# Vision tower with a routed expert layer: 24 of 44 expert tiles are worked on between the steps of the last image group

## The chip, the cores and the metric

The kernel runs on one core of a Trainium2 chip. The metric is the device time of one execution in microseconds (us); lower is better. Engines are called by the names of the profile: PE (TensorE, matmul) with its weight loads PEld, DVE (VectorE), ACT (ScalarE), POOL (GpSimd), SP (SyncE, which issues DMAs here).

## What is computed

64 images of 3x176x208 pixels become 143 patches of 16x16 each, and with two class tokens 145 tokens of 128 numbers an image, 9280 tokens in all. The reference, cut to its layers (`ln` is a layer norm):

```python
h = concat(cls, patch_embed(x)) + pos
h = h + fast_weight_attention(ln(h))        # 8 heads, one inner gradient step per image
h = h + silu(wave_features(ln(h)))          # rounded sine and cosine of 64 waves
h = h + ln(y + causal_attention(y)) with y = ln(h)
t = ln(y4 + attention(y4) @ Wo) with y4 = ln(h)           # 8 heads, 16 wide
probs = softmax(t @ gate_W + gate_b); e = argmax(probs); gw = max(probs)
h = h + gw * (gelu(t @ W1[e] + b1[e]) @ W2[e] + b2[e])    # 8 experts, 128 -> 512 -> 128
```

Everything is float32. The change concerns the last line: each token goes through the one expert (of 8) that its gate picks.

## The kernel before, in words

**Groups.** The images are worked on in 16 groups (`CHUNKS`) of four images, 580 tokens each (`T`; five blocks of 116). The program is a hand-made software pipeline. `body(i)` works on several groups at once: `front` (first attention) of group i+1, `trig_step` (wave features) of group i, `back` and `back_end` (both later attentions) of group i-1, and `route` (gate and placing of the rows) of group i-2. Each engine has its own copy of `body`, with 32 ticks (`TICKS`); in each tick the engine issues its own part of those stages, in the order in which they are written. Engines meet only through semaphores (`need`). Every queue is in order: what stands behind a waiting instruction waits too.

**The end of the pipeline.** `body(15)` has `trig` of group 15, `back` of 14 and `route` of 13. `body(16)` has only `back` and `back_end` of group 15 (the last group) and `route` of 14. `body(17)` has only `route` of 15. In these two bodies the steps of one group follow one another, each waiting for the one before. In `back` (line 1406) the ticks that matter are 1 (`x3T`, transposes), 2 (`q3`, `k3`), 3 and 4 (scores, values), 7 (ACT's exp, line 1159), 8 (DVE's sum and division), 9 (`pTa`, line 1441), 10 (`oT`), 11 (`o3`, norm), 12 (`h3`: line 850 waits with `need_routed` until the rows of the group before have left the `rows` buffer), 13, 14 (`x4T`), 16 to 18 (`q4`, `k4`, `v4`) and 23 to 31 (`s4`, maxima on DVE, line 865). `back_end` (line 1544) has the attention of four images, then `o4` (line 1559), `onT` and `wo` (line 1568). Then DVE has `y4_stats` and `t_out`, POOL the `ln` "5" between them (line 516). `route` has tick 4 (`tT`), 6 (`gate`, line 1531), 7 (ACT's exp), 8 (DVE), 9 (`rank`, line 1537, then DVE up to `run`, line 956). POOL then scatters the rows (t, h3, weight, token number) of the group into the DRAM buffer `expert_rows` by indirect DMA, one region for each expert (line 584, five a group).

**Padding.** Once the last group but one is placed, SP writes 56 blocks of 128 padding rows behind the rows of each expert (line 446), so that its last tile reads nothing undefined; POOL's last scatter waits for them (line 581).

**Tiles.** After group 15 is routed, DVE works out for 44 tiles of 256 rows (`TILES`) which expert and start each has (lines 1008 to 1038). Then comes the tail, one tile after another, in eight sets of tile buffers (`TB`):

- SP loads the first weights W1, b1 and the rows (`load_tile`, lines 458 to 462), ACT's queue loads W2 and b2 (`load_second`, lines 1256 and 1258);
- PE turns the rows (line 1640), DVE copies them out (`tile_in`, line 1045), PE makes four hidden blocks in four PSUM banks (`hidden`, line 1629), ACT applies gelu (line 1247), PE makes the product (`product`, line 1620), DVE adds b2, weight and residual (`tile_end`, lines 1054 and 1059);
- POOL scatters the result to the output with two indirect DMAs (`store_tile`, line 632). There are four output buffers (`OB`); `tile_in` waits before line 1048 for the store of the tile four before it.

On PE one round is `hidden` of tile k-1, the transposes of tile k, `product` of tile k-2.

Of the kernel before, what the change touches and what calls it, by code (L numbers as in the profile page):

```python
# [26 lines left out]
ALU = mybir.AluOpType  # L27
# [44 lines left out]
TB = 8  # L72
NOWHERE = 16384
# [56 lines left out]
def vit_tower(nc, x, cls_tok, tok_W, tok_b, tok_cls, tok_pos, W_phi, b_phi, W_e, b_e, W_g, g_bias, W_psi, b_psi,  # L130
# [3 lines left out]
    with ExitStack() as ctx:  # L134
# [3 lines left out]
        def sem(name):  # L138
# [9 lines left out]
        patch_w = sb("patch_w", [2 * C * PS, PS // 2, D])  # L148
# [51 lines left out]
        h1_tok = sb("h1_tok", [TT, NT, D])  # L200
        h1_hold = sb("h1_hold", [TT, NT, D])
# [23 lines left out]
              for b in range(2)]  # L225
# [44 lines left out]
        trig_all = trig_buf[:, :, :, :, :].rearrange("p s a j k -> p (s a j k)")  # L270
        places = [trig_all[:, TILE_WORDS * b:TILE_WORDS * b + TILE_WORDS] for b in range(5)]
        places += [trig_w[:, TILE_WORDS * b:TILE_WORDS * b + TILE_WORDS] for b in range(2)]
        places += [qk_room[:, 0:TILE_WORDS]]
        tail_w = [p[:, 0:2 * FF] for p in places]
        tail_rows = [p[:, 1024:1024 + 2 * ROW].rearrange("p (a c) -> p a c", a=2) for p in places]
        tail_b2 = [p[:, 1024 + 2 * ROW:1024 + 2 * ROW + D] for p in places]
        tail_b1 = [p[:, 1152 + 2 * ROW:1152 + 2 * ROW + FC] for p in places]
        tail_tT = [wnew[:, 2 * b:2 * b + 2].rearrange("p a d -> p (a d)") for b in range(2)]
        tail_hid = [attn_flat[:, 1024 * b:1024 * b + 1024].rearrange("p (f k) -> p f k", f=FC) for b in range(2)]
        tail_out = [attn_flat[:, 2048 + MT * b:2048 + MT * b + MT].rearrange("p (a d) -> p a d", a=2) for b in range(OB)]  # L280
# [115 lines left out]
        def _(sp):  # L396
# [45 lines left out]
            sp.wait_ge(padded_at, 1)  # L442
            for e in range(E):
                start = sp.value_load(pad_start[0:1, e:e + 1], min_val=0, max_val=E * REGION - 128 * PADS)
                for u in range(PADS):
                    sp.dma_start(expert_rows[bass.ds(start + 128 * u, 128)], pad_rows[:, :]).then_inc(padded, 16)

            def load_tile(k, b, first):

                if not first:  # L450
# [4 lines left out]
                start = sp.value_load(where_i[0:1, of_tile(k), 0:1].rearrange("p a b -> p (a b)"), min_val=0, max_val=E * REGION)  # L455
                e = sp.value_load(where_i[0:1, of_tile(k), 1:2].rearrange("p a b -> p (a b)"), min_val=0, max_val=E - 1)
                loaded = tile_loaded[b]
                sp.dma_start(tail_w[b][:, 0:FF], W1[bass.ds(e, 1)].rearrange("e d f -> d (e f)")).then_inc(loaded, 16)
                sp.dma_start(tail_b1[b], b1_cols[bass.ds(e, 1)].rearrange("e p k -> p (e k)")).then_inc(loaded, 16)
                if first and k == 0:  # L460
                    sp.wait_ge(routed, 80 * CHUNKS)
                sp.dma_start(tail_rows[b], expert_rows[bass.ds(start, MT)].rearrange("(a p) c -> p a c", a=2)
                             ).then_inc(loaded, 16)

            sp.wait_ge(scratch_set, 48)
            sp.wait_ge(tile_at, 2)
            take_waits(sp, sp_waited)
            for b in range(TB):
                load_tile(b, b, True)
            with sp.Fori(1, TILES // TB) as i:  # L470
                for b in range(TB):
                    load_tile(TB * i + b, b, False)
            for b in range(TILES % TB):
                load_tile(TILES - TILES % TB + b, b, False)
# [4 lines left out]
        def _(pool):  # L479
# [113 lines left out]
            def body(i, embeds=True, fronts=True, trigs=True, backs=True, routes=True):  # L593
                for tick in range(TICKS):
# [1092 lines left out]
```

## Time and profile before

| | us |
|---|---|
| median of 3 runs (lowest, highest) | 2957.78 (2953.19, 2971.46) |
| profiled execution, its own time | 2960.66 |
| span of that execution in the trace | 2958.9 |
| PE busy | 2155.6 (73%) |
| DVE busy | 2092.8 (71%) |
| ACT busy | 1671.7 (56%) |
| POOL busy | 701.4 (24%) |
| mean granted PE clock (1 is 2.4 GHz, 0.5 is 1.2 GHz) | 0.797 |

The span runs from the first to the last instruction; 1.8 us of the execution's own time lie around it. In a row of the timeline the first number is the start, the second the length in us, and the bracket the idle time of the engine before it and what ended it.

### The profile page before, as it was taken

How to read it: one execution, taken by the hardware profiler on the slowest of the kernel's cores; microseconds unless marked ns; L12 is line 12 of the kernel's file. 1: busy time of each engine (PE TensorE's matmuls, PEld its weight loads, DVE VectorE, ACT ScalarE, POOL GpSimd, SP SyncE). 2: the span in 40 equal slices, each digit the busy share in tenths (PEclk: the TensorE clock that was granted, in tenths of full speed). 3: DMA queues.
4: the chain of work that ended last, by engine and by line, in shares of the span. 5: the costliest groups of instructions: out<-in, count | busy, mean ns of one | idle time of the engine just before them, and what ended most of it. 6: DMA issues, size and time to landing. Idle time of an engine off the chain costs nothing.

```text
span 2958.9 us, 56080 instructions
## 1 busy us (share of the span) xinstructions
PE 2155.6 (73%) x20869; PEld 1428.0 (48%) x20869; DVE 2092.8 (71%) x4229; ACT 1671.7 (56%) x1521; POOL 701.4 (24%) x547
## 2 busy tenths in 40 slices
PE   3577777777877787777776777777777766755698
PEld 3434454545454444545453545454544534343587
DVE  2578878786868786877868786878786876532233
ACT  0275666575757475666666565757475666612243
POOL 1112131222213130413121222223130302020245
PEclk6687878796878787788879797978787876855799
DMA  7503030303121120303030303121120000021675
GB/s 94 69 13 48 13 43 3 49 10 41 17 38 21 22 36 13 45 13 46 7 48 6 49 10 40 18 38 21 22 36 1 10 1 9 1 75 35 188 240 156
DMA packets 166493, 121.73 MB, mean 41 GB/s; under 512 B 40343, under 2 KB 157015, under 8 KB 166224
## 3 DMA queue, kind: packets, MB, share of 16 engines
q1 hardware_dynamic: 122256, 88.94, 19.2%
q10 hardware_dynamic: 29632, 14.62, 1.9%
q0 software_dynamic: 14336, 14.46, 1.8%
q8 instruction: 183, 3.00, 0.5%
q14 instruction: 86, 0.70, 0.1%
HBM read 95.64 MB, written 23.02 MB: 40 GB/s over the span
## 4 chain that ended last, share of the span: by engine, by line
PE 38%; DVE 24%; issue 14%; ACT 11%; POOL 7%; DMA 4%; SPq 1%; DVEq 0%; POOLq 0%; ACTq 0%
DVE kbuf L798 6%; PE psum L1330 6%; PE psum L1395 6%; ACT trig_buf L1130 6%; PE psum L1504 5%; PE psum L1518 4%; POOL rstd L519 3%; DVE m L865 3%; ACT trig_buf L1197 3%; DMA out_dram<-attn_room,tail_ids 3%; DVE bn L726 2%; DVE kbuf L806 2%; PE psum L1315 2%; DVE x_room L739 2%; PE psum L1350 1%
## 5 line engine op out<-in xcount | busy, mean ns | idle before, releaser
L1130 ACT ACTIVATE trig_buf<-kbuf 128x2320 f32<-128x2320 int16 x512 | 1067.8, 2135 | 124.4 <-PE psum L1395 91.8
L1395 PE MATMUL psum<-trig_buf,trig_w 128*32 128x290 f32 x8192 | 694.6, 466 | 131.5 <-ACT trig_buf L1130 125.7
L798 DVE TENSOR_SCALAR kbuf<-x2T,lut_s,lut_b 128x580 int16<-128x580 f32 x1024 | 620.5, 667 | 6.9 <-ACT x2T L1093 6.9
L1395 PEld LDWEIGHTS psum<-trig_buf,trig_w 128*32 128x32 f32 x8192 | 238.8, 120 | 445.5 <-ACT trig_buf L1130 229.0
L808 DVE TENSOR_SCALAR kbuf<-kbuf 128x4640 int16<-128x4640 int16 x256 | 354.5, 1385 | 8.8
L1330 PE MATMUL psum<-packed,patch_w 96*128 96x143 f32 x1024 | 213.6, 387 | 89.1 <-POOL packed L543 81.5
L516 POOL TENSOR_SCALAR ve<-mv 116x5 f32<-116x5 f32 x80 | 29.6, 370 | 945.1 <-DVE mv L731 945.1
L1330 PEld LDWEIGHTS psum<-packed,patch_w 96*128 96x128 f32 x1024 | 201.2, 279 | 103.7 <-POOL packed L543 83.2
L1197 ACT ACTIVATE trig_buf<-psum 73x1160 f32<-73x1160 f32 (+1 forms) x128 | 145.0, 1133 | 183.2 <-PE psum L1504 183.0
L865 DVE TENSOR_REDUCE m<-psum 73x8 f32<-73x1160 f32 (+1 forms) x128 | 173.6, 1356 | 90.5 <-PE psum L1486 90.5
L1504 PE MATMUL psum<-qk_room 32*73 32x145 f32 (+1 forms) x2048 | 148.4, 431 | 113.0 <-ACT trig_buf L1197 109.9
L806 DVE TENSOR_SCALAR kbuf<-kbuf 128x2320 int16<-128x2320 int16 x256 | 202.9, 792 | 4.1
L557 POOL TENSOR_TENSOR h_tok<-h_hold,h_tok 116x640 f32<-116x640 f32 x16 | 27.4, 1711 | 733.1 <-ACT h_tok L1138 733.1
L584 POOL DMA_INDIRECT expert_rows<-rows,row_index x80 | 142.5, 1781 | 231.2 <-issue 141.6
L1504 PEld LDWEIGHTS psum<-qk_room 32*73 32x73 f32 (+1 forms) x2048 | 96.0, 210 | 163.4 <-ACT trig_buf L1197 130.1
L543 POOL COPY packed<-patches 96x1144 f32<-96x1144 f32 x64 | 144.6, 2261 | 92.3 <-DMA patches<-in_x_dram 47.5
L878 DVE RECIPROCAL r<-psum 116x40 f32<-116x40 f32 x16 | 6.5, 408 | 207.6 <-PE psum L1559 207.6
L1518 PE MATMUL psum<-trig_buf,v 73*32 73x145 f32 (+1 forms) x2048 | 134.5, 438 | 20.9 <-ACT trig_buf L1197 20.9
L1092 ACT ACTIVATE xT<-psum 128x464 f32<-128x464 f32 x32 | 17.9, 558 | 224.9 <-PE psum L1315 224.9
L519 POOL TENSOR_TENSOR rstd<-ve,minus_half 116x5 f32<-116x5 f32 x80 | 134.6, 1683 | 6.7
L1491 PE MATMUL psum<-ident,m 73*128 73x73 f32 (+1 forms) x128 | 37.0, 289 | 127.3 <-DVE m L865 125.8
L1518 PEld LDWEIGHTS psum<-trig_buf,v 73*32 73x32 f32 (+1 forms) x2048 | 86.6, 163 | 61.0 <-ACT trig_buf L1197 27.9
(299 smaller groups left out, 3454.9 us busy)
## 6 DMA issues: line engine op xcount, KB each, us to landing
patches<-in_x_dram SPq DMA_DIRECT2D x192, 143.0 KB, 4.3
patches<-in_x_dram SPq DMA_DIRECT2D x192, 142.3 KB, 5.9
expert_rows<-pad_rows SPq DMA_DIRECT2D x58, 129.0 KB, 3.0
trig_buf<-expert_rows SPq DMA_DIRECT2D x29, 258.0 KB
trig_buf<-in_L_ffn_W_dram ACTq DMA_DIRECT2D x29, 256.0 KB
trig_buf<-in_L_ffn_W_dram SPq DMA_DIRECT2D x29, 256.0 KB
trig_w<-expert_rows SPq DMA_DIRECT2D x10, 258.0 KB
trig_w<-in_L_ffn_W_dram ACTq DMA_DIRECT2D x10, 256.0 KB, 4.0
```

The lines of the kernel that those rows point to most:

```text
L519: nc.gpsimd.tensor_tensor(rstd[name][:, :], ve[name][:, :], minus_half[:, :], ALU.pow).then_inc(sem_out, 1)
L543: nc.gpsimd.tensor_copy(packed[:, m % 2].rearrange("p k (w h) -> p k w h", w=PW), patches[:, m % 2].rearrange("p w (h k t) -> p k w h t", ...
L798: i = v.tensor_scalar(kbuf[:, b, 1, j], x2T[:, :], lut_s[:, n:n + 1], lut_b[:, n:n + 1], ALU.mult, ALU.add)
L806: v.tensor_scalar(kbuf[:, b, 0], kbuf[:, b, 1], float(LUT // 4), None, ALU.add).then_inc(t_dve, 1)
L808: v.tensor_scalar(kbuf[:, b], kbuf[:, b], LUT - 1, None, ALU.bitwise_and).then_inc(t_dve, 1)
L865: v.tensor_reduce(m4[0:n, r % 2, :].rearrange("p (j e) -> p j e", j=NJ)[:, :, HD:HD + 2], bk[0:n, :, 0:2 * N].rearrange("p j (g k) -> p j ...
L1130: a.activation(trig_buf[:, g % 2, cs], kbuf[:, g % KB, cs], ACT.Sin, bias=MINUS_PI, scale=FROM_LUT).then_inc(t_act, 1)
L1197: a.activation(p4[i % 2][0:n, t].rearrange("p j g k -> p j (g k)"), bk[0:n, :, 0:2 * N], ACT.Exp, scale=float(HD) ** -0.5).then_inc(b_act, 1)
L1330: i = mm(fr[:, m // 2, NPATCH * (m % 2):NPATCH * (m % 2) + NPATCH], patch_w[:, k], packed[:, m % 2, k], start=(k == 0), stop=(k == PS // 2 ...
L1395: i = mm(acc_ps[32 * j:32 * j + 32, half, 0:HALF], trig_w[:, at:at + 32], trig_buf[:, g % 2, cs, j, HALF * half:HALF * half + HALF], start ...
L1504: k = mm(bk[0:n, j, N * g:N * g + N], k4T[rows_j, g, at + k0:at + k0 + n], q4T[rows_j, g, at:at + N], start=True, stop=True)
L1518: last = mm(acc_ps[32 * j:32 * j + 32, i % 2, N * g:N * g + N], v4[0:n, t, i, NJ * g + j], p4[i % 2][0:n, t, j, g], start=(t == 0), stop=( ...
```

## The change

24 tiles (`EARLY`, the number of full tiles that the first 14 groups are sure to give, however the tokens fall) are worked on inside `body(16)` and `body(17)`; 20 tiles stay in the tail. A step k is one round on each engine: on PE `hidden(k-1)`, the transposes of tile k and `product(k-2)`; on ACT `gelu(k-1)` and the load of W2 for tile k+5 (from tile 8 on); on DVE `tile_in(k)` and `tile_end(k-2)`; on POOL `store_tile(k-2)`. Steps 0 to 15 stand at the end of 16 ticks of `body(16)`, 16 and 17 in `back_end` (behind `o4` and behind `onT`), 18 to 21 in ticks 1, 3, 5 and 7 of `body(17)`, 22 to 25 in its tick 10, behind the routing of the last group. On POOL, steps 16 and 17 stand ahead of the `ln` "5".

The tiles are placed twice: at tick 31 of `body(15)` for 24 tiles, from the counts of groups 0 to 13, and at tick 9 of `body(17)` for the other 20. SP loads tiles 0 to 7 whole (W2 and b2 too) once `h2` of group 15 is done, and writes the padding behind the loads of tile 15. Early tiles have two PSUM banks for their hidden blocks instead of four, and one each for the transposes and for the product, so each of these waits for the eviction before it. The tile buffers lie in rooms that are free by then (patches, `x1`, `h1`, the second half of `trig_buf`), which is why several buffers become 128 partitions high. The tail is written out instead of looped.

```diff
+EARLY = -(-(T * (CHUNKS - 2) - E * (MT - 1)) // MT)
+STEPS_IN_TICKS = {2: 0, 3: 1, 4: 2, 6: 3, 7: 4, 8: 5, 10: 6, 11: 7, 12: 8, 14: 9, 15: 10, 16: 11, 18: 12, 19: 13, 20: 14, 21: 15}
+STEPS_IN_END = {"o4": 16, "onT": 17}
+STEPS_IN_ROUTE = {1: (18,), 3: (19,), 5: (20,), 7: (21,), 10: tuple(range(22, EARLY + 2))}
+PADS_AT = 16
...
+        def tile_hid_ps(k, f):
+            if k < EARLY:
+                return acc_ps[:, f % 2, 0:MT]
+            return (bk, acc_ps)[f // 2][:, f % 2, 0:MT]
...
 # SP, load_tile
+                if k == EARLY:
+                    sp.wait_ge(tile_at, 4)
...
+                if k == 0:
+                    sp.wait_ge(routed, 80 * (CHUNKS - 2))
...
+                if k == EARLY:
+                    sp.wait_ge(routed, 80 * CHUNKS)
...
+                if k < TB:
+                    sp.dma_start(tail_w2[b].rearrange("p (k d) -> p k d", k=FC),
+                                 W2[bass.ds(e, 1)].rearrange("e (k p) d -> p (e k) d", p=128)).then_inc(tile_w2[b], 16)
+                    sp.dma_start(tail_b2[b], b2[bass.ds(e, 1)].to_broadcast([128, D])).then_inc(tile_w2[b], 16)
...
+            need(sp, t_pe, TRIG_PE, "proj", CHUNKS - 1)
...
+            need(sp, t_pool, TRIG_POOL, "h2", CHUNKS - 1)
...
             sp.wait_ge(tile_at, 2)
...
+            for k in range(PADS_AT):
+                load_tile(k)
+            padding()
+            for k in range(PADS_AT, TILES):
+                load_tile(k)
...
 # POOL, body
+                    for k in steps.get(tick, ()):
+                        step(k)
...
+                for k in end_steps.values():
+                    step(k)
                 if backs:
                     ln(r_dve, ROUTE_DVE, "5", EPS, i - 1, r_pool, ROUTE_POOL)
...
 # DVE, body
+                    if places and tick == places[0]:
+                        placing(*places[1:])
+                    for k in steps.get(tick, ()):
+                        step(k)
...
                     softmax_end(i - 1)
+                    if end_steps:
+                        step(end_steps["o4"])
                     y4_stats(i - 1)
+                    if end_steps:
+                        step(end_steps["onT"])
...
+            body(CHUNKS - 1, fronts=False, places=(TICKS - 1, 0, EARLY, CHUNKS - 3))
+            body(CHUNKS, fronts=False, trigs=False, steps={t: (k,) for t, k in STEPS_IN_TICKS.items()},
+                 end_steps=STEPS_IN_END)
+            body(CHUNKS + 1, fronts=False, trigs=False, backs=False, steps=STEPS_IN_ROUTE,
+                 places=(RUN_TICK, EARLY, TILES, CHUNKS - 1))
...
 # ACT
+            def step(k):
+
+                if 1 <= k <= EARLY:
+                    gelu(k - 1)
+                if TB <= k + TB - 3 < EARLY:
+                    load_second(k + TB - 3)
...
+            for k in range(EARLY, EARLY + TB - 2):
+                load_second(k)
+            for k in range(EARLY, TILES):
+                gelu(k)
...
 # PE
+            def step(k):
+
+                if 1 <= k <= EARLY:
+                    hidden(k - 1)
+                if k < EARLY:
+                    turned(k)
+                if k >= 2:
+                    product(k - 2)
```

## Rows read from the trace of the kernel before

**Rows 1.** The page: the chain that ended last, shares of the span.
```profile
PE 38%; DVE 24%; issue 14%; ACT 11%; POOL 7%; DMA 4%; SPq 1%; DVEq 0%; POOLq 0%; ACTq 0%
```
**Rows 2.** Windows: busy time of each engine, granted clock, DMA share, GB/s by stage.
```profile
core 0: us, PE busy (x) PEld busy (x) DVE busy (x) ACT busy (x) POOL busy (x), PEclk, DMA share, GB/s
2484.00:2496.00 12.00, 12.00 (x75) 7.46 (x77) 9.14 (x20) 6.57 (x5) 6.20 (x3) 0.50 0.13 28
...
2605.60:2672.50 66.90, 35.23 (x143) 27.61 (x143) 19.01 (x67) 11.62 (x21) 13.34 (x11) 0.54 0.39 113
2672.50:2723.40 50.90, 30.38 (x392) 19.67 (x392) 12.32 (x10) 10.68 (x12) 0.00 (x0) 0.52 0.03 10
2723.40:2748.00 24.60, 12.16 (x52) 10.53 (x52) 9.25 (x41) 1.70 (x6) 1.42 (x2) 0.50 0.00 0
2748.00:2771.40 23.40, 0.00 (x0) 0.00 (x0) 5.00 (x22) 0.00 (x0) 6.42 (x5) 0.50 0.64 140
2771.40:2955.00 183.60, 171.33 (x1144) 156.07 (x1144) 66.18 (x220) 74.70 (x177) 85.14 (x88) 0.98 0.71 217
```
**Rows 3.** Timeline of the tail: the rounds of tiles 10 and 34, one tile's parts.
```profile
2810.53 0.42 DVE L1045 COPY wnew<-psum 128x256 f32<-128x256 f32 x1
...
2846.76 0.97 POOL L632 DMA_INDIRECT out_dram<-attn_room,tail_ids  x1 [0.31 <-issue]
...
2848.91 1.89 PE L1629 MATMUL psum<-wnew,trig_buf 128*128 128x256 f32 x8
...
2849.54 1.77 ACT L1247 ACTIVATE attn_room<-psum,trig_buf 128x256 f32<-128x256 f32 x4 [1.39 <-PE psum L1629]
...
2850.64 0.38 PE L1640 MATMUL psum<-ident,trig_buf 128*128 128x128 f32 x2
...
2850.85 1.95 PE L1620 MATMUL psum<-trig_buf,attn_room 128*128 128x128 f32 x16
...
2852.10 0.61 DVE L1059 SCALAR_TENSOR_TENSOR attn_room<-attn_room,trig_buf 128x128 f32<-128x128 f32 x2
...
2909.65 0.42 DVE L1045 COPY wnew<-psum 128x256 f32<-128x256 f32 x1
```
**Rows 4.** Timeline: the first two tiles of the tail, PE's hidden blocks.
```profile
2772.63 3.78 PE L1629 MATMUL psum<-wnew,trig_buf 128*128 128x256 f32 x8 [0.52 <-DVE wnew L1045]
...
2777.24 1.99 PE L1629 MATMUL psum<-wnew,trig_buf 128*128 128x256 f32 x8 [0.52 <-DVE wnew L1045]
```
**Rows 5.** Timeline of the last group's ticks 6 to 14, and the padding.
```profile
2621.28 2.10 PE L1531 MATMUL psum<-gate_w,pT 128*116 128x8 f32 x10 [0.80 <-ACT pT L1093]
...
2628.70 0.40 PE L1441 MATMUL psum<-ident,attn_room 73*73 73x73 f32 x1 [5.32 <-DVE attn_room L833]
...
2635.35 38.05 SPq L446 DMA_DIRECT2D expert_rows<-pad_rows  x56
...
2650.16 1.40 DVE L852 SCALAR_TENSOR_TENSOR rows<-y_tok,rstd_y,h_tok 116x128 f32<-116x128 f32 x5 [5.84 <-DMA expert_rows<-rows,row_index]
...
2656.42 1.23 PE L1315 MATMUL psum<-ident,x_tok 116*128 116x116 f32 x5 [16.08 <-DVE x_tok L739]
```
**Rows 6.** Timeline of the end of the last group, from `o4` to `run`.
```profile
2723.49 2.39 PE L1559 MATMUL psum<-ident,attn_room 128*116 128x128 f32 x10 [0.53 <-ACT attn_room L1188]
...
2734.49 0.24 POOL L516 TENSOR_SCALAR ve<-mv 116x5 f32<-116x5 f32 x1 [75.22 <-DVE mv L731]
...
2737.56 1.23 PE L1315 MATMUL psum<-ident,rows 116*128 116x116 f32 x5 [5.81 <-DVE rows L910]
...
2747.87 0.15 DVE L956 TENSOR_TENSOR run<-run,psum 128x8 f32<-128x8 f32 x1
```
**Rows 7.** Timeline between the routing and the tail.
```profile
2754.61 0.45 ACTq L1256 DMA_DIRECT2D trig_buf<-in_L_ffn_W_dram  x1
...
2771.62 1.28 ACT L1247 ACT_TABLE_LOAD   x1 [28.95 <-issue]
...
2773.89 0.47 ACT L1247 ACTIVATE attn_room<-psum,trig_buf 128x256 f32<-128x256 f32 x1 [0.99 <-PE psum L1629]
```

More of the change, by code:

```diff
@@ L267, in vit_tower @@
         odd_w = attn_flat[0:C * PS, 1024:1024 + PS // 2 * D]
[L270 to L275, printed above, removed]
@@ L440, in _, with padding, load_tile @@
                 body(i)
[L442 to L450, printed above, removed]
+            def padding():
+                sp.wait_ge(padded_at, 1)
+                take_waits(sp, sp_waited)
+                for e in range(E):
+                    start = sp.value_load(pad_start[0:1, e:e + 1], min_val=0, max_val=E * REGION - 128 * PADS)
+                    for u in range(PADS):
+                        sp.dma_start(expert_rows[bass.ds(start + 128 * u, 128)], pad_rows[:, :]).then_inc(padded, 16)
+            def load_tile(k):
+                b = k % TB
+                if k >= TB:
                     sp.wait_ge(tile_mm, k - TB + 1)
@@ L1225, in body @@
                         front(tick, i + 1)
+                    for k in steps.get(tick, ()):
+                        step(k)
                 if trigs:
@@ L1237, in _ @@
             body(CHUNKS - 1, fronts=False)
-            body(CHUNKS, fronts=False, trigs=False)
-            body(CHUNKS + 1, fronts=False, trigs=False, backs=False)
-            def gelu(k, b, first):
-                if not first:
-                    act.wait_ge(tile_mm, k - 1)
-                for f in range(FC):
-                    act.wait_ge(tile_hid, FC * k + f + 1)
-                    a.activation(tail_hid[b % 2][:, f], tile_hid_ps[f], ACT.Gelu_apprx_tanh,
-                                 bias=tail_b1[b][:, f:f + 1]).then_inc(tile_gelu, 1)
@@ L1589, in body @@
                         trig_step(tick, i)
+                    for k in steps.get(tick, ()):
+                        step(k)
                 def fill(k):
@@ L1645, in _ @@
-            for b in range(TB):
-                tile(b, b)
-            with pe.Fori(1, TILES // TB) as i:
-                for b in range(TB):
-                    tile(TB * i + b, b)
-            for b in range(TILES % TB):
-                tile(TILES - TILES % TB + b, b)
-            hidden(TILES - 1, (TILES - 1) % TB)
-            product(TILES - 2, (TILES - 2) % TB)
-            product(TILES - 1, (TILES - 1) % TB)
+            body(CHUNKS, embeds=False, fronts=False, trigs=False, steps={t: (k,) for t, k in STEPS_IN_TICKS.items()},
+                 end_steps=STEPS_IN_END)
@@ L1657 @@
+            body(CHUNKS + 1, embeds=False, fronts=False, trigs=False, backs=False, steps=STEPS_IN_ROUTE)
+            for k in range(EARLY, TILES):
+                if k > EARLY:
+                    hidden(k - 1)
+                turned(k)
+                if k >= EARLY + 2:
+                    product(k - 2)
+            hidden(TILES - 1)
+            product(TILES - 2)
+            product(TILES - 1)
 SU_DVE = 46
```

394 lines of the change are left out of this document (219 added, 175 removed).

## The prediction

> **What bounds the kernel now.** I read the page's chain first. It is spread over PE 38%, DVE 24%, ACT 11% and 14% of "issue" [rows 1]: no engine is the bound everywhere, so the change has to be priced by stage. The windows by stage come next [rows 2]. Up to 2605.6 us the groups overlap. From there the last group runs alone, one step waiting for the other. In its ticks PE is busy 35.2 of 66.9 us, in its attention 30.4 of 50.9, in its last part 12.2 of 24.6, all at a granted clock near 0.5; then come 23.4 us without any matmul. The tail is the opposite: PE is busy 171.3 of 183.6 us at a clock of 0.98 (2.4 GHz). So the tail is bound by PE, and ahead of it lie some 90 us of idle PE. The change moves PE work from the first kind of stage to the second. The timelines say what a tile costs and what the last group's chain waits for [rows 3 to 7].
>
> **What leaves the tail.** The copies of tiles 10 and 34 start at 2810.53 and 2909.65 [rows 3]: 24 tiles take 99.1 us, 4.13 each. The first and last tiles, which have their own pace, stay. Term: -99. It could be 94, if the stores and loads that set part of the pace in mid-tail weigh less in a short one, or 102.
>
> **What a step costs.** At 2.4 GHz PE needs 1.89 (hidden) + 0.38 (transposes) + 1.95 (product) = 4.2 us [rows 3]. Two PSUM banks instead of four make hidden blocks 3 and 4 wait for gelus 1 and 2 (four gelus take 1.77 us, the first starts 0.63 us after the matmul [rows 3]), some 0.2 us: 4.3 to 4.4. At 1.2 GHz the hidden part alone took 3.78 us against 1.99 a tile later [rows 4], so a step would be about 8. DVE's `tile_end` is 0.42 + 0.61 and a handover, 1.2 us; POOL's store of a tile 0.97 + 0.31 + 0.97, 2.3 us; ACT's eight W2 loads took from 2754.61 to 2771.6, 2.1 us each [rows 3, 7]. Beside four gelus that makes 3.9 us on ACT, just under PE's 4.3.
>
> **The chain of the last group with the steps in it.** Every queue is in order, so a step delays what stands behind it, except where PE idled anyway. I walk the queues between fixed points; "before" is the time between them in the trace.
>
> *Steps 0 to 2*, `x3T` (2605.6) to the end of the gate matmul (2621.28 + 2.10): before 17.8 us. Added on PE: transposes 0.4, `hidden(0)` and transposes 2.5 with 1.3 for ACT's gelu table, a full step 4.3: 8.5 us. Off go three waits of 0.8 [the first in rows 5] and some 3 us, as the group's own matmuls run at the higher clock once PE is filled: +3. With the clock low throughout 13.2 - 2.4: +11. I take +5, nearer the low end, because the tail's clock rose within its first tile [rows 4].
>
> *Steps 3 to 5*, gate to `pTa`: before 5.3 us [rows 5]. PE's step 3 takes 4.3; ACT has its gelus done at 2.8, issues a W2 load (4.9), loads the exp table (1.28 us a load [rows 7], 6.2), does both exps (1.4, 7.6) and loads gelu's again (8.9). PE's step 4 hangs on that gelu with two banks full from 5.3 to 9.3, and ends at 12.7. DVE closes that step (14.0), and only then has its tick 8 (4.3 us, from the exp to `pTa` in the trace): 18.3. So +13, and +1 for a clock that falls in PE's idle 4 us: +14 (10 to 18).
>
> The Trainium skill, "ScalarE: Activation LUTs", section "What ACT_TABLE_LOAD costs", puts a switch at 1283 ns of load plus about 1380 ns of drain. The row of this trace shows 1.28 us for the load, and here the load at 2771.62 follows at once on the DMA issue before it. Of six added switches about four lie on the path: by the page's figure the sum would be some 5.5 us higher.
>
> *Steps 6 to 8*, `pTa` to `x4T`: before 27.7 us, 16.1 of them idle PE, since `h3` waited for the rows' scatter (5.84 us) and then for norms [rows 5]. PE's 13 us of steps fit in. POOL's queue decides: store of tile 3, scatter (7.9 us, as before), store of tile 4, norm. The scatter lands earlier, because the 38 us of padding [rows 5] no longer share the DMA engines with it; I put `h3` at 18 us behind `pTa` against 21.5. Then DVE's step 8 and two stores on POOL stand ahead of the next norm (+5). Together +1.5 (-3 to +6).
>
> *Steps 9 to 15*, `x4T` (2656.4) to the first `s4` (2672.5): before 16.1 us with hardly a wait. Seven steps are 30.1, plus 2 until the clock has risen; off go 5 (`q4`, `k4`, `v4` at the higher clock, 10 us before) and 2 of waits: +25 (20 to 34). This is the dearest place: 3.6 us a step, nearly the tail's 4.1. The maxima and the attention up to `o4` hold no step: 0.
>
> *Steps 16 to 19*, end of `o4` (2723.49 + 2.39) to end of `tT` (2738.8): before 12.9 us [rows 6]. Step 16 begins at the low clock (7 us), `onT` follows at 7 instead of 1.3, step 17 ends at 12.1, `wo` at 13.4. DVE has its norm's first half until 17.3 and closes step 17 at 19.2. POOL, in order, stores tile 15 (21.7) before it does the `ln` "5" (23.2), which before started beside DVE's work. `t_out` ends at 24.7. PE's step 18 runs under that, but `hidden(18)` waits for a copy on DVE behind `t_out`: 25.2 to 29.3, then `tT`: 30. So +17 (13 to 24).
>
> *Steps 20 and 21*, `tT` to `run`: before 9.2 us [rows 6]. Step 20 (4.3) with 0.8 hidden, step 21 held by the table loads around the gate's exp, DVE's closing before its tick 8: 17.4 to 18, +9 (6 to 13).
>
> *Steps 22 to 25* and the second placing stand where PE had 23.4 us of nothing [rows 2]. PE's 15 us and DVE's 6 us of placing (5 before) fit. ACT's first six W2 loads now come after its last early gelu (about 13.5 us after `run`), 6 x 2.1 = 12.6 us: the first tail gelu at 26, as before (2773.89 - 2748.0 = 25.9 [rows 7]). 0 (-6 to +4).
>
> *What I cost at nothing:* the first placing (6 us of small DVE work at tick 31 of `body(15)`, where DVE next waits for `h2`; without that cover 1.5 us late, and the norm it delays has 30 us to spare); the loads of tiles 0 to 7 (about 6.5 MB at 217 GB/s [rows 2], 30 us, from 2570, wanted from 2609 on); the padding, which SP starts after about step 10 and ends 38 us later, while step 16 is over 70 us away. Without that cover step 16 would wait for its tile.
>
> **Sum.** 5 + 14 + 1.5 + 25 + 17 + 9 = 71.5; 3 for handovers that I left out; -99: -24.6 us. The profiled execution took 2960.66 (span 2958.9 and 1.8 around it): 2936. The median shown is 2.9 us lower, so on its scale 2933. That is my forecast.
>
> **Rivals.**
> *The clock stays low (0.13).* PE was granted 0.50 for 12 us in which it was busy throughout [rows 2], so filled time alone does not bring 2.4 GHz; and the last group's stages all ran near 0.5. Against it: the tail's clock rose within one tile of the same matmuls [rows 4]. Price: some 20 tiles' worth in steps 1 to 21 at 3.9 us more is 78; about 33 vanish where PE waits anyhow. Then +45 - 25: 2978, slower than before. It turns the sum once more than half of these steps run at 1.2 GHz. A page bears on it: "TensorE: Matmul & The Clock Gate", section "HAM oscillation — how this bites in real kernels", of the Trainium skill, says that idle stretches between bursts drop the clock each time, so that every burst starts slow.
> *The steps cost less than walked (0.22).* In my walk PE still idles some 35 us inside the stages that hold steps (before `h3`'s norm, in steps 4, 17 and 21). If half of that is not there, the range's low ends hold: -45, 2913. For it: each engine has slack beside PE. Against: in-order queues close a step on all engines before the next tick.
> *A step waits for its tile (0.07).* SP's queue holds 56 padding issues between tiles 15 and 16, 38 us [rows 5], and a row load at the tail's start took until 2771.4. If padding is issued later than I think, step 16 stands for some 15 us: 2948.
>
> **How the numbers follow.** The forecast has 0.58, with 2916 to 2955 as its own range. About 1% (29.6 us) is what a measurement of this kernel can tell from no change, so faster starts at 2928. The cheap rival lies below it; of the forecast's 0.58 about 0.2 do: faster 0.41. Slower (over 2987) is only the upper part of the clock rival and a bad end of several terms: 0.07. The rest, 0.52, is within 1%. The range from 2908 to 2963 leaves out the clock rival and a little below.
>
> **What would show it.** Right: tail of 20 tiles at 4.0 to 4.2 us each; granted clock of `x3T` to `s4` up from 0.54 to over 0.8; that stage 67 + 45 = 112 us, with the longest PE idle before `x4T`; `o4` to `run` 22.1 + 26 = 48 us; first tail gelu 26 us after `run`; padding ended before `o4`. Wrong: a clock under 0.65 there with hidden parts of 3.8 us; PE waiting at line 1640's successor for DMA inside `body(16)`; a tail much off 4.1 us a tile; a last group lengthened by under 55 or over 95 us.

## The result, and the profile after

The changed kernel takes 2935.31 us (median of 12 runs, 2926.01 to 2944.67) against 2957.83 for the one before (12 runs, 2953.14 to 2971.46): ratio 0.9921, 95% interval 0.9906 to 0.9935. That is 22.5 us, 0.8%: a gain clear of the noise, but within the 1% at which the prediction drew its line. It forecast 2933.

The profiled execution took 2933.7 us (span 2932.0). The page's chain is spread as before [rows 1], with less DMA in it:

```profile
PE 38%; DVE 24%; issue 13%; ACT 12%; POOL 7%; DMA 2%; SPq 1%; ACTq 1%; DVEq 0%; POOLq 0%
```

The windows answer to [rows 2]; they end at `pTa`, `x4T`, the first `s4`, the end of `o4`, `run` and the end:

```profile
core 0: us, PE busy (x) PEld busy (x) DVE busy (x) ACT busy (x) POOL busy (x), PEclk, DMA share, GB/s
2599.70:2639.30 39.60, 31.24 (x177) 25.47 (x177) 15.32 (x43) 17.81 (x33) 8.55 (x7) 0.83 0.24 62
2639.30:2669.30 30.00, 20.32 (x123) 17.39 (x123) 14.64 (x64) 7.07 (x15) 17.28 (x17) 0.80 0.61 160
2669.30:2713.40 44.10, 37.74 (x223) 31.10 (x223) 9.64 (x31) 16.93 (x37) 12.33 (x12) 0.93 0.82 177
2713.40:2768.60 55.20, 33.25 (x404) 22.35 (x404) 13.34 (x14) 11.74 (x13) 2.91 (x3) 0.50 0.51 120
2768.60:2814.70 46.10, 34.84 (x202) 29.36 (x201) 17.82 (x71) 15.91 (x32) 13.16 (x14) 0.87 0.23 62
2814.70:2932.00 117.30, 94.41 (x610) 83.79 (x609) 40.29 (x144) 38.08 (x92) 53.38 (x53) 0.92 0.60 171
```

In the stages that hold steps PE was busy about half of the time before [rows 2]; with the steps it is busy 68 to 86%, and the clock is 0.80 to 0.93 instead of about 0.5. Only the maxima and the attention (the fourth line), which hold no step, stayed at 0.50. The time moved like this (us, from one milestone of the two traces to the next):

| from, to | before | after | difference | predicted |
|---|---|---|---|---|
| `x3T`, end of gate | 17.8 | 19.8 | +2.0 | +5 |
| `pTa` | 5.3 | 19.8 | +14.4 | +14 |
| `x4T` | 27.7 | 30.1 | +2.4 | +1.5 |
| first `s4` | 16.1 | 44.0 | +28.0 | +25 |
| end of `o4` | 53.4 | 55.3 | +1.9 | 0 |
| end of `tT` | 12.9 | 28.7 | +15.8 | +17 |
| `run` | 9.2 | 17.5 | +8.3 | +9 |
| first tail gelu | 25.9 | 29.1 | +3.2 | 0 |
| end | 185.0 | 88.1 | -96.9 | -99 |

With 3 us of handovers the prediction had -24.6; the traces have -21.0. The other 5.9 us between the two spans lie ahead of `x3T` (2605.6 and 2599.7), where nothing was changed. In the thirteen profiled runs of kernels with the change, `x3T` starts between 2596.2 and 2611.5 under the same code, so this is scatter. I therefore compare kernels by the time from `x3T` to the end, which leaves it out: 353.3 us before, 332.3 after.

Four places of the timeline say what the steps cost. Each row has its start, its length and, in brackets, the idle time ahead of it with its releaser.

```profile
2623.85 1.28 ACT L1237 ACT_TABLE_LOAD   x1 [1.55 <-issue]
2625.15 1.17 ACT L1237 ACTIVATE attn_room<-attn_room 73x1160 f32<-73x1160 f32 x1
...
2626.46 1.28 ACT L1301 ACT_TABLE_LOAD   x1
...
2628.28 2.08 PE L1653 MATMUL psum<-wnew,trig_w 128*128 128x256 f32 x4 [3.62 <-ACT trig_buf L1301]
...
2630.15 0.64 PE L1666 MATMUL psum<-ident,trig_w 128*128 128x128 f32 x2
...
2630.57 3.35 PE L1641 MATMUL psum<-packed_room,trig_buf 128*128 128x128 f32 x16
...
2639.27 0.28 PE L1526 MATMUL psum<-ident,attn_room 73*73 73x73 f32 x1 [1.15 <-DVE attn_room L881]
...
2669.34 1.23 PE L1400 MATMUL psum<-ident,x_tok 116*128 116x116 f32 x5 [7.32 <-DVE x_tok L787]
...
2703.79 0.38 PE L1666 MATMUL psum<-ident,h_tok_room 128*128 128x128 f32 x2
2704.00 1.95 PE L1641 MATMUL psum<-trig_w,trig_buf 128*128 128x128 f32 x16
...
2705.79 1.03 PE L1653 MATMUL psum<-wnew,h_tok_room 128*128 128x256 f32 x4
2707.02 1.13 PE L1653 MATMUL psum<-wnew,h_tok_room 128*128 128x256 f32 x4 [0.20 <-ACT trig_buf L1301]
2707.99 0.38 PE L1666 MATMUL psum<-ident,trig_buf 128*128 128x128 f32 x2
2710.15 0.17 DVE L1076 CAST tail_ids<-h_tok_room 128x2 int32<-128x2 f32 x1 [5.53 <-DMA out_dram<-trig_buf,tail_ids]
2710.80 2.65 PE L1641 MATMUL psum<-h0T,trig_buf 128*128 128x128 f32 x16 [2.43 <-DVE trig_buf L1083]
...
2784.78 3.92 PE L1653 MATMUL psum<-wnew,patch_room 128*128 128x256 f32 x8 [4.38 <-DVE wnew L1073]
...
2843.88 1.20 ACT L1301 ACTIVATE trig_buf<-psum,patch_room 128x256 f32<-128x256 f32 x3 [15.77 <-issue]
```

First, step 4: two table loads around the exp hold PE for 3.62 us, as walked. Second, the steady steps: transposes at 2703.79 and 2707.99, a period of 4.20 us, just under the prediction's 4.3 to 4.4. Third, the surprise at 2710.15: DVE waits 5.53 us for the store of an earlier tile, and PE with it. Fourth, from 2784.78 PE works at the low clock (3.92 us for eight matmuls) after 4.38 us of nothing.

The prediction's term for the padding was nothing. A row gives its place, from 2681.8 to 2720.8, beside the steps 11 to 15 and their stores:

```profile
2681.76 39.02 SPq L471 DMA_DIRECT2D expert_rows<-pad_rows  x56
```

### The profile page after: what moved, and what is told of

Read it like the earlier page. It is cut to its first block, busy times and chain, and to the rows that moved or that the text cites. A ratio compares the mean times of both kernels' runs of the same rounds, so it can differ in the third digit from the quotient of the medians.

```text
span 2932.0 us, 55603 instructions
## 1 busy us (share of the span) xinstructions
PE 2150.3 (73%) x20869; PEld 1417.9 (48%) x20869; DVE 2097.7 (72%) x4261; ACT 1680.4 (57%) x1526; POOL 703.2 (24%) x547
## 4 chain that ended last, share of the span: by engine, by line
PE 38%; DVE 24%; issue 13%; ACT 12%; POOL 7%; DMA 2%; SPq 1%; ACTq 1%; DVEq 0%; POOLq 0%
DVE kbuf L846 6%; PE psum L1415 6%; ACT trig_buf L1208 6%; PE psum L1480 6%; PE psum L1589 5%; PE psum L1605 4%; POOL rstd L559 3%; DVE m L913 3%; ACT trig_buf L1275 3%; DVE bn L774 2%; DVE kbuf L854 2%; PE psum L1400 2%; DVE x_room L787 2%; PE psum L1435 1%; PE psum L1653 1%
## 5 line engine op out<-in xcount | busy, mean ns | idle before, releaser
L1415 PE MATMUL psum<-packed_room,patch_w_room 96*128 96x143 f32 x1024 | 211.6, 384 | 89.3 <-POOL packed_room L583 81.8
L1415 PEld LDWEIGHTS psum<-packed_room,patch_w_room 96*128 96x128 f32 x1024 | 199.2, 276 | 103.8 <-POOL packed_room L583 83.3
L597 POOL TENSOR_TENSOR h_tok<-h_hold_room,h_tok 116x640 f32<-116x640 f32 x16 | 27.4, 1710 | 730.7 <-ACT h_tok L1216 730.7
L583 POOL COPY packed_room<-patch_room 96x1144 f32<-96x1144 f32 x64 | 145.5, 2275 | 91.7 <-DMA patch_room<-in_x_dram 47.4
L634 POOL DMA_INDIRECT out_dram<-trig_buf,tail_ids x88 | 86.4, 981 | 211.2 <-DVE trig_buf L1088 157.7
```

The costliest lines, as they stand in the source:

```text
L583: nc.gpsimd.tensor_copy(packed[:, m % 2].rearrange("p k (w h) -> p k w h", w=PW), patches[:, m % 2].rearrange("p w (h k t) -> p k w h t", ...
L1415: i = mm(fr[:, m // 2, NPATCH * (m % 2):NPATCH * (m % 2) + NPATCH], patch_w[:, k], packed[:, m % 2, k], start=(k == 0), stop=(k == PS // 2 ...
```

## The experiments

The kernels ran in three sets (the first four of the table, the next four, the last four); those of one set share the runs of the kernel before, whose median was 2956.1, 2960.9 and 2959.5. Ratios are to the kernel before; "from `x3T`" is the time from `x3T` to the end in the profiled run.

| kernel | median us | ratio, 95% interval | from `x3T` |
|---|---|---|---|
| after_again | 2940.57 | 0.9936, 0.9913 to 0.9960 | 327.8 |
| pads_after_19 | 2936.52 | 0.9916, 0.9888 to 0.9943 | 324.1 |
| w2_loads_early | 2930.12 | 0.9905, 0.9884 to 0.9926 | 328.4 |
| steps_in_s4 | 2928.19 | 0.9899, 0.9877 to 0.9922 | 319.6 |
| padding_after_7 | 2966.67 | 1.0018, 1.0003 to 1.0034 | 358.0 |
| early_16 | 2948.49 | 0.9970, 0.9954 to 0.9986 | 344.0 |
| no_gelu_early | 2931.16 | 0.9902, 0.9876 to 0.9927 | 322.0 |
| ln5_first | 2937.93 | 0.9930, 0.9908 to 0.9953 | 330.4 |
| dve_step_17_first | 2934.21 | 0.9923, 0.9898 to 0.9948 | 328.7 |
| comb_5_in_s4 | 2924.17 | 0.9884, 0.9860 to 0.9908 | 315.6 |
| comb_8_in_s4 | 2918.90 | 0.9869, 0.9844 to 0.9894 | 309.7 |
| comb_8_and_17 | 2913.60 | 0.9854, 0.9828 to 0.9879 | 302.7 |

**after_again**, the changed kernel once more.

> The changed kernel itself, as the yardstick of this set. Two readings of its gain stand against each other. Theory A (the walk of the prediction): the tail loses 97 us (measured 96.9 in the first pair of traces) and the last group gets 76 us longer, so 21 us are gained in the changed part; the other 6 us of that pair lie ahead of it, where nothing changed, and are chance. Then the gain over several pairs is 20 to 24 us. Theory B: the new places of the buffers also speed up the overlapped groups, so the 6 us are part of the gain in every run: then the span from the start to the h2 of group 15 is shorter than before in this run too, by 4 to 8 us.

`x3T` starts at 2609.6, not earlier than before (2605.6), so theory B is out: the places of the buffers speed up nothing ahead of it. The gain of this set is 15.5 us (interval 12 to 26), less than theory A's 20 to 24, though the interval holds both.

It is the yardstick for the others: the changed kernel has 332.3 and 327.8 us from `x3T`, so a difference under some 4.5 us in one trace shows nothing. By medians the two runs of the same kernel lie 5.3 us apart; a claim on a median below needs an interval that is clear of both (0.9906 to 0.9960). Up to `x4T` the two agree within 0.4 us; they part in the stretch with the store waits (99.3 and 97.4 us from `x4T` to the end of `o4`) and behind `run`, where the first tail gelu came after 26.6 us instead of 29.1.

**pads_after_19: does the padding slow the stores?**

```diff
-PADS_AT = 16
+PADS_AT = 20
```

> The padding is issued behind the load of tile 19 instead of tile 15. Theory A: in the changed kernel the 39 us of padding fall on steps 12 to 15 and slow the stores of the tiles, so that the four output buffers come free late (DVE waited 5.5 and 3.3 us for stores, PE 2.4 for DVE). Later padding meets no step: 4 to 6 us faster than the changed kernel, and s4 begins that much earlier. Theory B: the late stores come from the steps themselves following each other at 4.2 us: no change (within 1 us).

The padding ran from 2719.2 to 2756.4, behind the steps of the ticks. DVE's waits for stores fell from 5.53 and 3.34 us to 0.83 and 0.43, and from `x4T` to the end of `o4` it took 93.5 us against 97.4 and 99.3. The maxima show a second effect (PE's scores, 16 matmuls each):

```profile
2717.09 0.17 DVE L1076 CAST tail_ids<-h_tok_room 128x2 int32<-128x2 f32 x1 [0.83 <-DMA out_dram<-trig_buf,tail_ids]
...
2721.71 0.73 PE L1571 MATMUL psum<-qk_room 32*73 32x145 f32 x16
...
2724.43 0.73 PE L1571 MATMUL psum<-qk_room 32*72 32x145 f32 x16
...
2729.82 1.25 PE L1571 MATMUL psum<-qk_room 32*72 32x145 f32 x16
...
2732.94 1.26 PE L1571 MATMUL psum<-qk_room 32*73 32x145 f32 x16
```

Without the wait ahead of them the first two scores still run at 2.4 GHz (0.73 us), with a period of 2.7 instead of 3.12 us. So the padding beside the stores costs 4 to 6 us. Other traces bear it out: the stretch takes 97.1 to 99.5 us in the five traces with gelu whose padding and ticks stand as in the change, and 93.0 to 93.5 in this kernel and the next two. The medians don't show it by themselves: 2936.5 is below 2940.6 of the same set but not below 2935.3 of the first, and the intervals overlap.

**padding_after_7: does a step wait for its tile, as the third rival had it?** The same line with 8.

> The padding stands behind the loads of tile 7, so the load of tile 8 stands behind 39 us of padding in SP's queue. Theory A (a step waits for its tile; the place of the padding is what kept the prediction's rival 'a step waits for its tile' away): the padding can start once group 14 is placed, some 2 us behind its run, the load of tile 8 follows 39 us later, and step 8 wants the rows some 15 us behind run: PE stands for 22 to 30 us in one of the steps 8 or 9 with DMA as the releaser, the stores beside the steps 11 to 15 are no longer slow, and the whole is 20 to 28 us slower than the changed kernel (2955 to 2965). Theory B (the loads have slack enough): under 5 us of wait, 2935 to 2942.

```profile
2652.64 41.39 SPq L471 DMA_DIRECT2D expert_rows<-pad_rows  x56
...
2700.05 0.69 PE L1666 MATMUL psum<-ident,patch_room 128*128 128x128 f32 x2 [31.20 <-DMA patch_room<-expert_rows]
...
2700.78 0.42 DVE L1073 COPY wnew<-psum 128x256 f32<-128x256 f32 x1 [29.80 <-PE psum L1666]
```

PE waits 31.2 us for the rows of tile 8, and DVE 29.8 for PE; `pTa` to `x4T` takes 63.4 instead of 30.1, and the whole gain is gone. This is theory A: the median (2966.7) lies just beyond its range, and against the kernel before of its own set it is 24 to 29 us worse than the changed kernel. The waits for stores are short here too (0.75 and 0.81 us), as it said. The rival's mechanism is real; in the change as made it is only kept away by the place of the padding.

**early_16: what does moving eight tiles less do?**

```diff
-EARLY = -(-(T * (CHUNKS - 2) - E * (MT - 1)) // MT)
+EARLY = 16
-STEPS_IN_ROUTE = {1: (18,), 3: (19,), 5: (20,), 7: (21,), 10: tuple(range(22, EARLY + 2))}
+STEPS_IN_ROUTE = {}
```

> 16 tiles between the steps, 28 in the tail; the steps in the routing of group 15 are empty. Theory A (the trace of the changed kernel: the steps 18 to 21 cost some 6 us up to tT and 8.3 up to run, the steps 22 to 25 some 3 in the bubble, and a tail tile 4.04): +32.3 for eight tiles more in the tail, -17 for the steps, together +15 (11 to 19) against the changed kernel; run no more than 29 us behind the end of o4. Theory B (the steps behind o4 only cost what they cost in the tail, since the engine order makes each wait): 0 to +4. Theory C (they were free, hidden beside waits): +30.

```profile
2665.80:2759.30 93.50, 68.68 (x622) 51.93 (x623) 23.20 (x45) 28.72 (x49) 15.26 (x15) 0.72 0.33 103
2759.30:2790.10 30.80, 13.76 (x83) 12.19 (x81) 11.11 (x47) 5.98 (x11) 5.29 (x6) 0.72 0.03 9
2790.10:2940.20 150.10, 111.68 (x728) 100.87 (x728) 47.25 (x168) 47.21 (x113) 61.06 (x61) 0.86 0.64 183
```

`run` to the end is 32.8 us longer than in the changed kernel (150.1, 117.3), the end of `o4` to `run` 15.3 shorter (30.8, 46.1), `x4T` to `o4` 4 to 6 shorter. By medians it is 13.2 us slower, within theory A's 11 to 19 (7.9 against after_again, whose interval it just touches; from `x3T` 12 to 16). So the last eight tiles, moved, cost some 20 of the 33 us that they save. DVE doesn't wait for stores in row one, although the padding is in its old place. What is missing beside the padding are ACT's five loads of W2 for the tiles 16 to 20, and while the padding is issued the DMA share is 0.76 where it was 1.07. So it takes both, padding and loads, to slow a store enough (this part is argued, not tried by itself).

**no_gelu_early: what does a table switch cost?** It leaves gelu out of the 24 early tiles:

```diff
-                    a.activation(..., ACT.Gelu_apprx_tanh,
+                    a.activation(..., ACT.Identity if k < EARLY else ACT.Gelu_apprx_tanh,
```

> The gelu of the 24 early tiles is an identity with the same bias and the same shapes, which leaves gelu out of these tiles; so no gelu table is loaded between exps in the last group. Theory A (the switch costs what its row shows, 1.28 us of load, and some four of the six added ones lie on the path): 4 to 7 us faster than the changed kernel; gate to pTa falls from 19.8 us to 17 or 18. Theory B (the price that the page 'ScalarE: Activation LUTs' of the Trainium skill gives, 1.28 of load and 1.38 of drain): 9 to 12 us faster. Theory C (the switches hide beside PE's steps): under 2 us.

```profile
2631.52 1.17 ACT L1237 ACTIVATE attn_room<-attn_room 73x1160 f32<-73x1160 f32 x1 [1.58 <-issue]
...
2633.23 1.13 PE L1653 MATMUL psum<-wnew,trig_w 128*128 128x256 f32 x4 [0.93 <-ACT trig_buf L1301]
...
2634.19 0.38 PE L1666 MATMUL psum<-ident,trig_w 128*128 128x128 f32 x2
...
2634.41 1.95 PE L1641 MATMUL psum<-packed_room,trig_buf 128*128 128x128 f32 x16
```

From the end of the gate to `pTa` it took 14.6 us instead of 19.8. Two loads are 2.6 us of that: PE's wait fell from 3.62 to 0.93. The other half is PE itself: behind the short wait the rest of step 4 ran at 2.4 GHz (1.13, 0.38, 1.95 us), behind the long one at 1.2 (2.08, 0.64, 3.35). From `x3T` to `run` 8.2 to 9.2 us went, and part came back as the tail then loads the table itself; by medians it is 4.1 us faster than the changed kernel in the first set and 9.4 faster than after_again, with overlapping intervals. Theory C is out. Between A (4 to 7) and B (9 to 12) the total doesn't decide; the rows do, for A, but for its stage A was too low. The Trainium skill, "ScalarE: Activation LUTs", section "What ACT_TABLE_LOAD costs", adds a drain of about 1.38 us to each load. In the rows of after above, the exp starts 0.02 us behind its load (2623.85 + 1.28, 2625.15), so no added drain is to be seen here and the measurement decides: the switch costs its 1.28 us, and what more it costs in this stage is PE's clock.

**ln5_first: does POOL's order set `tT`?** POOL does the `ln` "5" between steps 16 and 17.

```diff
 # POOL, body
-                for k in end_steps.values():
-                    step(k)
+                if end_steps:
+                    step(end_steps["o4"])
                 if backs:
                     ln(r_dve, ROUTE_DVE, "5", EPS, i - 1, r_pool, ROUTE_POOL)
+                if end_steps:
+                    step(end_steps["onT"])
```

> POOL does the ln 5 between step 16 and step 17 instead of behind both, so it doesn't wait for the store of tile 15. Theory A (POOL's order sets tT, as the prediction had it): DVE's wait of 4.8 us for rstd goes, the end of o4 to the end of tT falls from 28.7 us by 3 to 5, and the whole is 3 to 5 us faster. Theory B (PE's step 18 and DVE's copy behind t_out take its place): under 1.5 us faster.

```profile
2777.95 2.08 PE L1655 MATMUL psum<-wnew,trig_buf 128*128 128x256 f32 x4 [1.05 <-ACT trig_buf L1303]
...
2791.79 0.25 POOL L556 TENSOR_SCALAR ve<-mv 116x5 f32<-116x5 f32 x1 [4.41 <-DVE mv L781]
...
2793.42 3.92 PE L1655 MATMUL psum<-wnew,patch_room 128*128 128x256 f32 x8 [4.37 <-DVE wnew L1075]
```

POOL now waits for the norm instead of the norm for POOL, yet the end of `o4` to the end of `tT` took 29.8 us (28.7 before the edit). This stretch has two lengths without any edit in it, by whether the second half of step 16 runs at 2.4 or 1.2 GHz; here it ran at 1.2 (the first row), in the profile after at 2.4:

```profile
2771.37 1.13 PE L1653 MATMUL psum<-wnew,trig_buf 128*128 128x256 f32 x4 [1.13 <-ACT trig_buf L1301]
```

Five traces with the fast half have 28.5 to 28.7 us, three with the slow one 30.6 to 30.7. Like with like, the edit gives 0.8 us. Theory B holds: PE has its 4.37 us of nothing and the slow `hidden(17)` as before. The prediction's walk put the delay on POOL's queue; its row was right, but it was not what came last.

**dve_step_17_first: is it DVE's order then?**

```diff
 # DVE, body
-                    y4_stats(i - 1)
                     if end_steps:
                         step(end_steps["onT"])
+                    y4_stats(i - 1)
```

> DVE does step 17 (the copy of tile 17's turned rows and the end of tile 15) ahead of the norm's statistics behind o4, instead of behind them; POOL's order stays. In the changed kernel PE turned tile 17 at 2777.14, DVE copied it at 2784.30 and hidden(17) began at 2784.78 after 4.38 us without work, at the low clock (3.92 us for eight matmuls instead of 2.1). Theory A (DVE's order sets tT here, which is why the ln 5 ahead of the store bought nothing): that idle is under 1 us, hidden(17) takes about 2.1, rstd no longer waits for store 15, and the end of o4 to the end of tT is 4 to 7 us shorter than 28.7. Theory B (the chain of the norm itself sets tT: wo, statistics, rstd, t_out take the same time): tT comes within 1.5 us of before and only idle PE moves behind it.

The end of `o4` to the end of `tT` fell to 24.6 us (28.7 with the same fast half of step 16), so theory A holds at its low end: PE's `hidden(17)` follows without the wait and at 2.4 GHz. comb_8_and_17 below repeats it with the slow half, 26.8 against 30.6. But 1.8 us came back between `tT` and `run`, and the median, 2934.2, doesn't tell it from the changed kernel. What came back is again the clock. Step 21 stands behind the table loads around the gate's exp; first its row in the profile after, then in this kernel's:

```profile
2805.39 1.13 PE L1653 MATMUL psum<-wnew,trig_w 128*128 128x256 f32 x4 [1.91 <-ACT trig_buf L1301]
```

```profile
2804.49 2.07 PE L1653 MATMUL psum<-wnew,trig_w 128*128 128x256 f32 x4 [1.91 <-ACT trig_buf L1301]
```

**w2_loads_early: ACT's six W2 loads behind the last gelus.** They are issued two at a time after gelus 22 to 24 instead of all behind gelu 23.

```diff
 # ACT, step
+                if k == EARLY - 2:
+                    act.wait_ge(tile_at, 4)
+                if EARLY - 2 <= k <= EARLY:
+                    load_second(2 * k - EARLY + 4)
+                    load_second(2 * k - EARLY + 5)
...
-            for k in range(EARLY, EARLY + TB - 2):
-                load_second(k)
```

> ACT issues the W2 loads of tiles 24 to 29 two at a time behind the gelus of steps 22, 23 and 24 instead of all six behind the last. Theory A: the start of the tail waits for ACT's issue of these loads (first tail gelu 29.1 us after run, PE had hidden blocks ready 7.7 us earlier): 5 to 8 us faster than the changed kernel. Theory B: the DMA engines set the pace there and the loads take as long wherever they stand, PE then waits for rows or W2 instead of gelu: within 2 us of the changed kernel.

```profile
2827.11 0.84 ACT L1301 ACTIVATE trig_buf<-psum,h_tok_room 128x256 f32<-128x256 f32 x2 [7.74 <-issue]
...
2842.38 1.70 ACT L1301 ACTIVATE trig_buf<-psum,patch_room 128x256 f32<-128x256 f32 x4 [6.24 <-PE psum L1655]
```

The first tail gelu came 26.2 us behind `run`: 0.4 less than in after_again, 2.9 less than in after. The loads only changed places: now an early gelu waits 7.74 us behind them, and PE's hidden blocks of tile 24 start 25.4 us behind `run` instead of 18.9. From `x3T` it is 328.4, no difference. The median is 10 us lower than that of after_again, but the intervals overlap and the trace shows no place for it; I count it as nothing shown, and theory B as the better reading.

**steps_in_s4: is there a cheaper place than the ticks behind `x4T`?** Steps 11 to 15 move into the ticks of the maxima, where PE idled 1.55 us for each, as in this row of the profile after:

```profile
2729.88 0.38 PE L1576 MATMUL psum<-ident,m 73*128 73x73 f32 x1 [1.55 <-DVE m L913]
```

```diff
-STEPS_IN_TICKS = {..., 15: 10, 16: 11, 18: 12, 19: 13, 20: 14, 21: 15}
+STEPS_IN_TICKS = {..., 15: 10, 23: 11, 24: 12, 25: 13, 26: 14, 27: 15}
```

> Steps 11 to 15 stand in ticks 23 to 27, between the s4 matmuls and DVE's maxima, instead of ticks 16 and 18 to 21. Theory A: a step costs its 4.2 us less the PE idle time that its tick has; ticks 16 to 21 have almost none, each s4 tick has some 1.7 us of 3.1: 5 times 1.5 to 2 us, so 7 to 10 us faster than the changed kernel. Theory B: in the s4 ticks a step holds DVE until its product is done, and the next maximum starts late, so the step costs at least as much there: 0 to 5 us slower.

```profile
2717.06 0.23 PE L1576 MATMUL psum<-ident,m 72*128 72x72 f32 x1
2717.22 0.73 PE L1571 MATMUL psum<-qk_room 32*73 32x145 f32 x16
...
2722.18 0.23 PE L1576 MATMUL psum<-ident,m 73*128 73x73 f32 x1
...
2724.99 0.17 DVE L1076 CAST tail_ids<-trig_buf 128x2 int32<-128x2 f32 x1 [3.97 <-DMA out_dram<-trig_buf,tail_ids]
...
2727.46 0.28 PE L1576 MATMUL psum<-ident,m 72*128 72x72 f32 x1 [4.39 <-DVE m L913]
```

A tick with a step takes 5.12 us (2722.18 - 2717.06) against 3.12 without: 2.0 us a step instead of 4.2. Of the 2.2 us saved, 1.55 are PE's idle time, now filled, and 0.68 the clock: the tick's own matmuls take 0.73 and 0.23 us instead of 1.26 and 0.38. `x4T` to the end of `o4` is 87.3 us, 10 to 12 less than in the changed kernel: theory A, and a bit more. The median is 7 to 12 us lower, but its interval still overlaps. The store wait under the padding is still there, so the two edits should add.

**The combinations.** comb_5_in_s4 has the edits of pads_after_19, steps_in_s4 and w2_loads_early. comb_8_in_s4 puts eight steps into the maxima:

```diff
+STEPS_IN_TICKS = {2: 0, 3: 1, 4: 2, 6: 3, 8: 4, 10: 5, 11: 6, 12: 7, 23: 8, 24: 9, 25: 10, 26: 11, 27: 12, 28: 13, 29: 14, 30: 15}
```

comb_8_and_17 has DVE's step 17 ahead of the statistics as well.

> Three edits together: the padding behind tile 19's loads, the steps 11 to 15 in the ticks of the maxima, the W2 loads of the tail's first six tiles between the last early gelus. Theory A (they add): x4T to run falls from 145 us to 131 to 134 (135.2 by the steps alone, 140.1 by the padding alone), run to the first tail gelu stays at 26, the whole 2918 to 2925. Theory B (the padding's gain was the stores beside the steps before the maxima, and those steps are now elsewhere): as the steps alone, 2925 to 2930.

> As comb_5_in_s4, with eight steps in the eight ticks of the maxima (8 to 15) and the earlier ones thinned out (0 to 7 in the ticks 2, 3, 4, 6, 8, 10, 11, 12). A step in a tick of the maxima cost 2.0 us in the run with five there (period 5.16 us against 3.12 without a step), a step behind q4, k4, v4 4.2. Theory A (that price holds for three more, and the step taken out of ticks 3 to 8 gives 0 to 4): 4 to 9 us faster than comb_5_in_s4, with the maxima at the full clock throughout. Theory B (DVE's and POOL's work for tiles, beside eight maxima, sets the pace: a period over 6 us): within 1.5 us.

> comb_8_in_s4 with DVE's step 17 ahead of the norm's statistics as well. Theory A: the gains add, 4 to 6 us under comb_8_in_s4, some 2908 to 2916 in all. Theory B: no difference to comb_8_in_s4 beyond 1.5 us.

They add: `x4T` to `run` is 131.5 us in the first, where 131 to 134 was expected, though up to the end of `o4` the later padding gives only 2.0 us here (87.3, 85.2) and the rest is the two lengths behind `o4`. The medians follow, 2924.2, 2918.9, 2913.6. The step from 5 to 8 is 5.3 us by medians (4 to 9 expected), all eight scores take 0.73 us and the period is 5.12 throughout. In the traces the three steps cost 6.3 us more in the stage of the maxima and give back 5.6 ahead of it and 6.0 ahead of `x4T`. The last edit gives 5.3 more, of which the end of `o4` to `run` shows 3.6 (48.0, 44.4). The intervals of neighbours overlap, so the single differences rest on the traces; those of the last two kernels are clear of the changed kernel's. Another 2.6 of the last trace's gain is no merit of the edit: the same step 4, behind the same wait, in comb_8_in_s4 and in comb_8_and_17:

```profile
2635.28 2.08 PE L1655 MATMUL psum<-wnew,trig_w 128*128 128x256 f32 x4 [3.64 <-ACT trig_buf L1301]
```

```profile
2638.31 1.13 PE L1655 MATMUL psum<-wnew,trig_w 128*128 128x256 f32 x4 [3.62 <-ACT trig_buf L1301]
```

The best version is 1.46% faster than the kernel before; its interval (0.9828 to 0.9879) lies below that of the changed kernel (0.9906 to 0.9935).

## Why the prediction came out

*The sum.* -24.6 forecast, -21.0 between the traces (-25.5 with after_again), -22.5 between the medians (-15.5 in the second set). Three terms carry it and were near: the tail (-96.9 for -99), the steps 3 to 5 (+14.4 for +14), the steps 16 to 21 (+24.1 for +26). That it came within 2.3 us of the median is partly luck: other terms were off by about 3 us each way, together the stages came 6.6 us above the walk, and the 3 us put in for handovers happen to cover nearly half of that.

*The clock.* "Up from 0.54 to over 0.8" is 0.86 from `x3T` to `s4`, a stage of 113.6 us where 112 was said. The first rival is out: steady steps show 1.03 + 1.13 us of hidden blocks, not 3.8. It was right on one thing in part, which the Trainium skill's "TensorE: Matmul & The Clock Gate", section "HAM oscillation — how this bites in real kernels", describes: after an idle stretch a burst starts slow. In the profile after the hidden blocks run at 1.2 GHz, all or in part, in steps 4, 6, 9, 16, 18 and 22 and at the start of the tail (3.75 to 3.92 us for eight matmuls where all are slow), but not in the steps between them. The walk had it at steps 4, 9 and 16; it costs some 2 to 3 us each time.

*Steps 0 to 2.* +2.0 for +5: the clock rose sooner than I took it to. It is 1.00 from 2607.0 on, 7.3 us behind `x3T`, and was 0.50 in all of this stage before.

*Steps 6 to 8.* +2.4 for +1.5: `h3` begins 19.2 us behind `pTa`, where the walk had 18 and the kernel before 21.5.

*Steps 9 to 15*, the term that I called the dearest, came to +28.0 for +25. What the walk missed is the step "the padding ... costs nothing": I asked only whether its end comes before step 16's load, not what it does to the stores beside it. DVE then waited 5.5 us, and 3.3 more ahead of the first maximum, which is the +1.9 where the attention was put at 0. pads_after_19 gets 4 to 6 us of it back: there the two stages come to +24.7 and -0.6, as the walk without the padding had them.

*Steps 16 to 19.* +15.8 for +17, but for a partly wrong reason: I had the norm wait for POOL's store. It did (4.78 us), but taking that away gave 0.8 us, and moving DVE's copy gave 4.

*Steps 22 to 25.* +3.2 for 0 in one trace and +0.7 in the other. The walk's W2 loads, 12.6 us, took 12.7 in after_again and 15.3 in after, where three of ACT's issues of b2 lasted 1.7 to 2.8 us instead of 0.4. So the term was sound and its scatter was not in it.

*The cheap-steps rival* (2913) was wrong for the change as it is: idle stayed where the walk had it. Of the slack that it named, step 17's was there to take (4 us). That the best combination ends at 2913.6 is chance: most of its gain comes from the ticks of the maxima, where the walk put no step and the rival named no slack.

*The tile rival* did not come about, as the loads of tiles 8 to 15 stand ahead of the padding; behind it they cost 24 to 31 us.

## What to carry to other kernels

Work that is moved from a stage bound by an engine into one where it idles is not free: here a moved tile cost 3.2 us on average for 4.0 saved (76 and 97 us for 24, by the table), and the place decides: 2.0 us a step beside DVE's maxima, about 4.2 behind `q4`, `k4`, `v4`. Put it in ticks where the engine waits for another each time, and look for the order on every engine: the instruction that another engine waits for must not stand behind one that waits itself.

When a transfer is costed at nothing because it ends in time, ask also what it does to the ones beside it.

## What the runs showed of the hardware

- The same idle stretch of PE, in the same place of the program, is followed by matmuls at 2.4 GHz in one run and at 1.2 GHz in another: 3.62 and 3.64 us inside step 4 (1.13 and 2.08 us for four matmuls), 1.91 us inside step 21 (1.13 and 2.07; the slow one in five of the eleven traces that have this step with its table loads). It is worth 1.8 to 2.6 us each time, so one trace against one trace can mislead by that much.
- A stall is paid twice where the clock falls behind it: two table loads of 1.28 us cost 5.2 us.
- What a step costs in the ticks of the maxima is 2.0 us, partly because PE, filled there, keeps 2.4 GHz for the group's own matmuls (0.73 instead of 1.26 us for 16).
- The wait for a store by POOL is 3.8 to 5.5 us when 56 blocks of padding and ACT's W2 loads share the DMA engines with it (a share of 1.07 while the padding was issued, in the profile after), and 0.8 when the padding stands elsewhere. The padding block's own median from issue to landing is 7.4 us, and was 3.0 before the change.
